# Pairwise bilinear products: two fp32r matmuls over 128 split rows become plain fp32 matmuls over two 64-row halves

## What was changed

W stays as it was loaded, with 8 pairs of each 16 in rows 0 to 63 and 8 in rows 64 to 127, and x is neither written twice nor split. A transpose takes 64 rows of the batch and two neighbouring entries of x (one column block of zeros stands ahead of the first entry), so that both row halves of x_t hold turned entries, shifted by one. A product is one plain fp32 matmul over the 64 rows of its half; the runs of the two halves of a fill alternate and write different PSUM banks. There are two copies of x_t, so that all entries of a tile are turned during the tile ahead of it. The ring has four chunks of 62 pairs, and a store takes 62 pairs. ScalarE and GpSimd take 7 fills of each tile. All of W and the second tile's x are loaded ahead of the first store.

```diff
-STORES = 16
+STORES = 8
 CHUNK = PAIRS // STORES
 RING = 4
 X_BUFS = 2
-DOUBLE_LEAD = 3
-W_GROUPS = (0, 2, 6, 12, 16, 20, 24, 28, FILLS - 1, FILLS)
-ROUND_LEAD, SPLIT_LEAD = 4, 3
-W_AFTER = (1, 3, 5, 7, 7)
-X_AFTER = 4
+X_ROW = (F + 1) * D
+HEAD = 17
+W_GROUPS = (0, 2, 5, 9, 13, 17, 21, 26, FILLS)
...
-STEADY = (products(0, 4) + [("own", (20, 28))] + products(4, 9) + [("own", (28, 32))] + products(9, 15)
-          + [("next", (0, 8))] + products(15, 24) + [("next", (8, 16))] + products(24, 27)
-          + [("next", (16, 20))] + products(27, 31))
-FIRST = ([("own", (0, 4))] + products(0, 3) + [("own", (4, 8))] + products(3, 7) + [("own", (8, 16))]
-         + products(7, 11) + [("own", (16, 20))] + products(11, 19)
-         + [("own", (20, 28))] + products(19, 22) + [("next", (0, 8))] + products(22, 25) + [("next", (8, 16))]
-         + products(25, 26) + [("own", (28, 32))] + products(26, 27) + [("next", (16, 20))] + products(27, 31))
-NEXT = [part for kind, part in STEADY if kind == "next"]
-W_LAST_IN = ("own", (28, 32))
+STEADY = (products(0, 12) + [("next", (0, 8))] + products(12, 16) + [("next", (8, 14))] + products(16, 20)
+          + [("next", (14, 20))] + products(20, 24) + [("next", (20, 26))] + products(24, 28)
+          + [("next", (26, 32))] + products(28, 31))
+FIRST = ([("own", (0, 8))] + products(0, 2) + [("own", (8, 16))] + products(2, 4) + [("own", (16, 24))]
+         + products(4, 6) + [("own", (24, 32))] + products(6, 12) + STEADY[12:])
 LAST = [fill for fill in STEADY if fill[0] != "next"]
 BODIES = (TILES - 2) // 2
 
 
-TO_SCALAR = (2, 6, 10, 14, 18, 22, 26, 28, 30)
-FIRST_TO_SCALAR = (3, 6, 9, 12, 15, 17, 19, 21, 23, 25, 28, 30)
+TO_SCALAR = (2, 6, 10, 14, 18, 22, 26)
...
+def parts_for(order, fill):
+
+
+    last_entry = max(LEFT[lo] + (lo // BANK_PAIRS % 2 == 0)
+                     for lo, _ in runs(fill * FILL, (fill + 1) * FILL, BANK_PAIRS))
+    made_in, kind = (FIRST, "own") if order is FIRST else (STEADY, "next")
+    places = [n for n, (k, part) in enumerate(made_in) if k == kind and part[0] <= last_entry]
+    return [(n % SLOTS, n // SLOTS + 1 - (0 if order is FIRST else len(STEADY) // SLOTS)) for n in places]
...
-        w_at = place
-        w_sb = sbuf("w_sb", [ROWS, PAIRS * D], fp32r)
-        xh_t = sbuf("xh_t", [ROWS, F, ROWS], fp32r)
-        xh_end = place
-        xl_t = sbuf("xl_t", [ROWS, F, ROWS], fp32r)
-        x_sb = sbuf("x_sb", [ROWS, X_BUFS, F * D], fp32)
+
+        w_sb = sbuf("w_sb", [ROWS, FILLS * PIECE], fp32)
+
+        x_t = sbuf("x_t", [ROWS, 2, F, ROWS], fp32)
+
+        x_sb = sbuf("x_sb", [ROWS, X_BUFS, X_ROW], fp32)
         ring = sbuf("ring", [ROWS, RING * CHUNK * D], fp32)
-        x_twice = sbuf("x_twice", [ROWS, 8, 2, D], fp32)
         ident = sbuf("ident", [ROWS, ROWS], fp32)
-
-
-        w_raw = sbuf("w_raw", [ROWS, (FILLS - 1) * PIECE], fp32, at=w_at + (PAIRS * D - (FILLS - 1) * PIECE) * 4)
-        w_raw_last = sbuf("w_raw_last", [ROWS, PIECE], fp32, at=xh_end - PIECE * 4)
         psum = ctx.enter_context(nc.psum_tensor("psum", [ROWS, SLOTS, FILL * D], fp32))
...
             def load_w(g):
                 lo, hi = W_GROUPS[g] * PIECE, W_GROUPS[g + 1] * PIECE
-                to = w_raw[:, lo:hi] if W_GROUPS[g] < FILLS - 1 else w_raw_last[:, :]
-                sp.dma_start(to, w[:, lo:hi]).then_inc(w_loaded[g], 16)
+                sp.dma_start(w_sb[:, lo:hi], w[:, lo:hi]).then_inc(w_loaded[g], 16)
...
+            sp.dma_start(x_sb[:, 0, D:(HEAD + 1) * D], x[0, :, 0:HEAD * D]).then_inc(x_head_loaded, 16)
             load_w(0)
-            sp.dma_start(x_sb[:, 0, head:], x[0, :, head:]).then_inc(x_loaded[0], 16)
-            for g in range(1, len(w_loaded) - len(W_AFTER)):
+            sp.dma_start(x_sb[:, 0, (HEAD + 1) * D:], x[0, :, HEAD * D:]).then_inc(x_loaded[0], 16)
+            for g in range(1, len(w_loaded)):
                 load_w(g)
-            for r in range(RING):
-                sp.sem_inc(stored[r], 16)
+            sp.dma_start(x_sb[:, 1, D:], x[1, :, :]).then_inc(x_loaded[1], 16)
             stores(FIRST, 0, -1)
...
         @block.tensor
         def _(pe):
-            def transposes(slot, part):
-
-                for at in range(part[1] - part[0]):
-                    last = nc.tensor.transpose(psum[:, slot, at * ROWS:(at + 1) * ROWS],
-                                               x_twice[:, at, :, :].rearrange("p a d -> p (a d)"), ident[:, :])
-                last.then_inc(filled, 1)
-
-            def multiply(slot, fill):
-
-                for lo, hi in runs(fill * FILL, (fill + 1) * FILL, BANK_PAIRS):
-                    nc.tensor.matmul(in_psum(slot, lo, hi), xh_t[:, LEFT[lo], :], w_sb[:, lo * D:hi * D],
-                                     start=True, stop=False)
-                    last = nc.tensor.matmul(in_psum(slot, lo, hi), xl_t[:, LEFT[lo], :], w_sb[:, lo * D:hi * D],
-                                            start=False, stop=True)
-                last.then_inc(filled, 1)
+            def transposes(slot, buf, part):
+                lo, hi = part
+                for at, e in enumerate(range(lo, hi)):
+                    for h in range(2):
+                        rows = slice(h * D, (h + 1) * D)
+                        to = h * PIECE + at * D
+                        turn = nc.tensor.transpose(psum[:, slot, to:to + D], x_sb[rows, buf, e * D:(e + 2) * D],
+                                                   ident[rows, rows])
+                        if e == hi - 1:
+                            turn.then_inc(filled[h], 1)
+
+            def multiply(slot, tile_parity, fill):
+                halves = [runs(fill * FILL + h * BANK_PAIRS, fill * FILL + (h + 1) * BANK_PAIRS, BANK_PAIRS)
+                          for h in range(2)]
+                for together in zip_longest(*halves):
+                    for h, run in enumerate(together):
+                        if run is None:
+                            continue
+                        lo, hi = run
+                        rows = slice(h * D, (h + 1) * D)
+                        col = (fill * BANK_PAIRS + lo % BANK_PAIRS) * D
+                        product = nc.tensor.matmul(in_psum(slot, lo, hi),
+                                                   x_t[rows, tile_parity, LEFT[lo] + 1 - h, :],
+                                                   w_sb[rows, col:col + (hi - lo) * D], start=True, stop=True)
+                        if hi % BANK_PAIRS == 0:
+                            product.then_inc(filled[h], 1)
 
             def fills(order, body, half):
-                split = -len(STEADY)
+                tile = half + 1
+                seen = [0 if order is FIRST else -len(STEADY)] * SLOTS
+
+                def wait_for_freed(slot, times):
+                    if times > seen[slot]:
+                        seen[slot] = times
+                        free_at = freed_at(order, body, half, times)
+                        pe.compute_val(free_at)
+                        pe.wait_ge(freed[slot], free_at)
+
                 for n, (kind, which) in enumerate(order):
                     slot = n % SLOTS
-                    free_at = freed_count(order, body, half, n)
-                    pe.compute_val(free_at)
-                    needed = split_needed(order, n)
-                    if needed is not None and needed > split:
-                        split = needed
-                        split_at = counted(order, body, half, parts_in(STEADY), parts_in(FIRST), split)
-                        pe.compute_val(split_at)
-                    else:
-                        needed = None
-                    if kind != "products":
-                        doubled_at = part_count(order, body, half, n)
-                        pe.compute_val(doubled_at)
-                        pe.wait_ge(x_doubled, doubled_at)
-                    elif order is FIRST:
-                        pe.wait_ge(w_split, which + 1)
-                    if needed is not None:
-                        pe.wait_ge(x_split, split_at)
-                    pe.wait_ge(freed[slot], free_at)
+                    wait_for_freed(slot, n // SLOTS)
                     if kind == "products":
-                        multiply(slot, which)
-                    else:
-                        transposes(slot, which)
-
-            for slot in range(SLOTS):
-                pe.sem_inc(freed[slot], 1)
+                        if order is FIRST and which in W_GROUPS:
+                            pe.wait_ge(w_loaded[W_GROUPS.index(which)], 16)
+                        for part_slot, times in parts_for(order, which):
+                            wait_for_freed(part_slot, times)
+                        multiply(slot, tile % 2, which)
+                        continue
+                    of = tile + (kind == "next")
+                    buf = of % X_BUFS
+                    if which[0] == 0:
+                        if order is FIRST and kind == "own":
```

(241 more changed lines are left out.)

1 line of the change is left out of this document (removed).

## The computation

```
# r_inputs: (2048, 32, 64) fp32, W: (496, 64, 64) fp32, y: (2048, 496, 64) fp32
idx_i, idx_j = np.triu_indices(32, k=1)          # 496 pairs i < j
vi = inputs[:, idx_i, :]
vj = inputs[:, idx_j, :]
vidots = jnp.einsum('bpd,pde->bpe', vi, W)
return vidots * vj
```

## Baseline

| | |
|---|---|
| median of 3 runs | 753.92 us |
| span of the profiled execution | 751.5 us |
| TensorE matmul busy | 636.6 us (85%) |
| VectorE busy | 561.9 us (75%) |
| ScalarE busy | 315.2 us (42%) |
| GpSimd busy | 381.5 us (51%) |
| data moved | 285 MB, mean 379 GB/s |
| stores of y | 256 of 992 KB |
| loads of x after the first tile | 15 of 1,024 KB |

### Its profile

The page is one execution under the profiler, slowest core; times in us unless marked ns, Lnnn a source line. Parts: engine busy times, 40 slices in busy tenths (PEclk is TensorE's granted clock), DMA queues, the critical chain, the costliest instruction groups (busy, mean ns, idle before and its releaser), DMA issues.

```text
span 751.5 us, 10853 instructions
## 1 busy us (share of the span) xinstructions
PE 636.6 (85%) x3392; PEld 528.3 (70%) x3392; DVE 561.9 (75%) x837; ACT 315.2 (42%) x374; POOL 381.5 (51%) x336
## 2 busy tenths in 40 slices
PE   4666588979798997979799897979899797979993
PEld 3445477767687786868688686868778686868763
DVE  5999867768686786869587676868678686858773
ACT  6766533524344352434344343434334243434421
POOL 0333453735457373645556463545637364555645
PEclk9875699999899899989999999999989998999997
DMA  7586289999999999999999999999999999999998
GB/s 289 208 331 259 122 304 422 391 389 413 360 423 379 417 397 400 426 373 422 379 427 380 420 417 383 426 378 427 372 421 399 401 425 378 421 373 426 416 418 369
DMA packets 40624, 285.15 MB, mean 379 GB/s; under 512 B 4513, under 2 KB 4641, under 8 KB 37921
## 3 DMA queue, kind: packets, MB, share of 16 engines
q1 hardware_dynamic: 40608, 284.97, 94.5%
HBM read 24.90 MB, written 260.05 MB: 379 GB/s over the span
## 4 chain that ended last, share of the span: by engine, by line
PE 36%; DMA 27%; POOL 15%; DVE 10%; issue 4%; ACT 4%; SPq 2%; POOLq 0%; ACTq 0%; DVEq 0%
DMA y<-ring 27%; PE psum L297 17%; PE psum L299 16%; POOL ring L476 15%; DVE w_sb L424 6%; DVE ring L452 3%; PE psum L290 3%; ACT ring L379 3%; SPq L262 1%; DMA x_sb<-x 1%; DVE xl_t L439 1%; SPq L250 1%; ACT xh_t L408 0%; ACT w_sb L351 0%; ACT x_twice L365 0%
## 5 line engine op out<-in xcount | busy, mean ns | idle before, releaser
L297 PE MATMUL psum<-w_sb,xh_t 128*128 128x512 f32 (+7 forms) x1440 | 506.3, 368 | 92.2 <-DVE ring L452 75.2
L476 POOL TENSOR_TENSOR ring<-ring,x_sb 128x128 f32<-128x128 f32 (+8 forms) x330 | 380.8, 1179 | 363.8 <-ACT ring L379 363.4
L452 DVE TENSOR_TENSOR ring<-psum,x_sb 128x256 f32<-128x256 f32 (+4 forms) x694 | 439.7, 686 | 155.4 <-DMA y<-ring 143.2
L299 PE MATMUL psum<-w_sb,xl_t 128*128 128x512 f32 (+7 forms) x1440 | 471.9, 354 | 0.0
L297 PEld LDWEIGHTS psum<-w_sb,xh_t 128*128 128x128 f32 x1440 | 291.0, 202 | 165.4 <-DVE ring L452 99.3
L379 ACT COPY ring<-psum 128x1024 f32<-128x1024 f32 (+1 forms) x149 | 149.3, 1003 | 388.1 <-PE psum L299 237.3
L299 PEld LDWEIGHTS psum<-w_sb,xl_t 128*128 128x128 f32 x1440 | 291.6, 202 | 22.8
L439 DVE TENSOR_TENSOR xl_t<-psum,xh_t 128x1024 fp32r<-128x1024 f32 (+1 forms) x81 | 80.4, 993 | 20.2 <-ACT xh_t L408 19.7
L290 PE MATMUL psum<-ident,x_twice 128*128 128x128 f32 x512 | 73.6, 283 | 11.6 <-ACT x_twice L365 8.5
L408 ACT CAST xh_t<-psum 128x1024 fp32r<-128x1024 f32 (+1 forms) x81 | 67.9, 839 | 28.9 <-PE psum L290 28.6
L290 PEld LDWEIGHTS psum<-ident,x_twice 128*128 128x128 f32 x512 | 60.1, 146 | 23.8 <-issue 14.6
(11 more groups left out here) (1 smaller groups left out, 0.1 us busy)
## 6 DMA issues: line engine op xcount, KB each, us to landing
y<-ring SPq DMA_DIRECT2D x256, 992.0 KB, 5.7
x_sb<-x SPq DMA_DIRECT2D x15, 1024.0 KB, 8.1
w_raw<-w SPq DMA_DIRECT2D x5, 1024.0 KB, 7.6
w_raw<-w SPq DMA_DIRECT2D x1, 1536.0 KB, 11.1
w_raw<-w SPq DMA_DIRECT2D x2, 512.0 KB, 4.9
x_sb<-x SPq DMA_DIRECT2D x1, 896.0 KB, 5.9
w_raw_last<-w SPq DMA_DIRECT2D x1, 256.0 KB, 5.9
x_sb<-x SPq DMA_DIRECT2D x1, 128.0 KB, 2.6
```

The costliest lines, as they stand in the source:

```text
L297: nc.tensor.matmul(in_psum(slot, lo, hi), xh_t[:, LEFT[lo], :], w_sb[:, lo * D:hi * D], start=True, stop=False)
L299: last = nc.tensor.matmul(in_psum(slot, lo, hi), xl_t[:, LEFT[lo], :], w_sb[:, lo * D:hi * D], start=False, stop=True)
L452: last = nc.vector.tensor_tensor(in_ring(lo, hi), in_psum(n % SLOTS, lo, hi), right_factors((half + 1) % X_BUFS, lo, hi), ALU.mult)
L476: last = nc.gpsimd.tensor_tensor(in_ring(lo, hi), in_ring(lo, hi), right_factors((half + 1) % X_BUFS, lo, hi), ALU.mult)
```

## Timing with the edit

New time over old: 0.9243, so faster.

| | before | after |
|---|---|---|
| median time | 753.67 us (751.74 to 756.5, 4 runs) | 697.63 us (696.87 to 698.76, 4 runs) |
| ratio, with its 95% interval | | 0.9243 (0.9213 to 0.9272) |
| span of the profiled execution | 751.5 us | 696.2 us |
| TensorE, VectorE, ScalarE, GpSimd busy | 636.6, 561.9, 315.2, 381.5 us | 550.3, 477.9, 181.8, 274.1 us |
| mean rate of the transfers | 379 GB/s | 410 GB/s |

The kernel became 56 us faster; the forecast was 800 us. The bytes moved are the same, 285 MB.

A forecast was written before the change was run, and what follows sets the result against it. Output transfers bound the kernel before; after the change TensorE would, at 39 + 6.5 + 3.3 = 49 us a tile. 16 x 49 = 784 us plus 16 us for first loads and last store made 800 us, between 705 and 870.

The forecast's parts named there:

- a partial overlap of the two row halves: TensorE's 512-column matmuls in each tile: the two halves overlap only partly, an estimated 1.37 times 28.5 us, 39 us.
- The cost of plain fp32: TensorE's products: a plain fp32 matmul over 64 rows was assumed to cost the same four partial products as before.
- The split of W: First 90 us: W is no longer rounded and split on ScalarE and VectorE, about 55 us less lost.
- The deeper ring and the larger stores: Output stores: larger stores alone move the same bytes; no gain was given for them, and the ring's depth was not mentioned.
- The strongest way to the other side: Full overlap: TensorE under 40 us a tile, transfers set 42.5 us, end about 710 us; faster by over 1%: 0.33.

## Looking back

### Why the prediction was wrong

**The step that failed: a partial overlap of the two row halves.** A tile is 128 batch rows, and its products are 31 fills of 1,024 columns in two PSUM banks; a record is one entry of TensorE in the trace. The forecast stretched their 28.5 us a tile by 1.37, to 39 us, since it held that TensorE works through a whole fp32 matmul of one half before the other's. The factor 1.37 came from no row. In the trace after, records of 512 columns of the two halves start 20 to 35 ns apart, and the next two 0.43 us later. A fill takes four such records, 0.86 us, where the kernel before took 0.92 us for its four fp32r matmuls. 31 fills make 27 us a tile, not 39. TensorE is busy 323 of 400 us in the steady part, 361 before, and the transfers, not TensorE, set the pace. One after the other, at the same 0.43 us a record, the products would take 53 us a tile. A kernel that made every product in one row half had no two records together and took 1,802 us, a fill 3.4 us in place of 0.86: one factor of two is the lost overlap, the other a pace of 0.853 us a record.

**Why the reasoning failed.** The order in the program was taken for the order of the work. The rows that it went by held only matmuls over all 128 rows, one start every 0.23 us. A plain fp32 matmul is two records, and the second one does not hold the other half up. Nor does TensorE keep to the order of whole matmuls. With the matmuls in blocks, the runs of two fills in one half and then those in the other, the kernel took 712.2 us instead of 697.6. There a 512-column matmul of half 1 started at 425.565 us, ahead of a 64-column one of half 0 that stands before it in the program and started at 426.311 us. So TensorE starts matmuls of a free half ahead of waiting ones of the other, within limits that were not measured. The Trainium skill ("TensorE: Matmul & The Clock Gate", The mechanism) describes a reorder window for weight loads, and matmuls that start and end strictly in program order; the first of these is not tested here, and the start at 425.565 us goes against the second. The Trainium skill ("TensorEngine Tiling (Array Packing)", Key Properties) says that different tiles of the array can load weights and multiply in parallel, and the starts 20 to 35 ns apart agree.

**The cost of plain fp32 was right.** It was taken as four partial products, each as dear as an fp32r pass. Each matmul is two records of 0.43 us for 512 columns, each close to twice the 0.23 us of one fp32r matmul. (The Trainium skill, "FP8 and Floating Point Precision", TensorE Precision Notes, counts four passes; two records at twice the time agree in the sum.)

**The split of W: right mechanism, a size too large. It is the main cause of the measured gain.** The forecast was 55 us less lost in the first tile. With the work of the split put back into the kernel after, it took 733.6 us, 36 us more. From 45 to 90 us VectorE was busy 43.92 of 45 us there, and the transfers ran at 181 GB/s, against 428. The 55 us do not follow from the rates either: the first 90 us before, at 262 and 234 GB/s, moved 14.3 MB less than the steady 407 GB/s would have, and that is 35 us.

**The deeper ring and the larger stores: missed.** The forecast let the stores move the same bytes and no more, and had no term for the ring. With stores of 31 pairs and a ring of half the bytes the kernel took 724.7 us, 27 us more; with the same small stores but a ring of full bytes 703.0 us. So 21.7 us come from the ring being twice as deep, and 5.4 us from the size of the store. The memory is that of the second part of W: W took 126,976 bytes a partition and takes 63,488, and the ring grew from 31,744 to 63,488. With the shallow ring VectorE waited 93.8 us for chunks between 220 and 620 us instead of 32.7, and the steady rate fell from 410 to 392 GB/s.

**The sum.** With the split and the shallow ring both back, and the matmuls still plain fp32 over 64 rows, the kernel took 758.8 us, 1.0046 (1.003 to 1.0063) of the kernel before. The two together account for 61 us, a little more than the whole gain of 56. What is left of the change gives no time by itself: that kernel moved 395 GB/s in the steady part against 403 before, and a little more in the first 131 us (38.6 against 36.2 MB). What the new matmuls give is that W can be used as loaded, and the memory.

**The strongest way to the other side came true.** It was written as a full overlap with the transfers setting 42.5 us a tile and an end at about 710 us. The transfers do set the pace, at 412 GB/s and 42 us a tile (17.3 MB). Its own terms, 16 tiles of 42.5 us and 16 us for the ends, make 696 us and not 710. That this lies so near the measured 697.6 is partly luck, since it rests on the ring: with half the ring and the small stores the same kernel took 724.7 us.

What stays open: why the transfers of a shallower ring run slower while their share of busy time reads 0.99; why the new form with the old ring and stores moves 392 GB/s in the steady part where the old form moved 403; and why the blocked order costs 2% with TensorE still idle 8% of the time.

### What to carry to other kernels

Before sizing a change of matmul form, ask what else the form forced: here the preparation of an operand held up the first tile, and its second copy took the memory of the output ring. When transfers are the bound, a ring twice as deep can be worth more than a store twice as large, 21.7 against 5.4 us, even where their busy share already reads 0.99 with the shallow ring. Two 64-row halves whose matmuls stand in turn and write different PSUM banks ran wholly side by side here; a pair of them in plain fp32 then took 0.86 us for 1,024 columns, against 0.92 us for the four fp32r matmuls over 128 rows.

### What was not expected of the hardware

With every product made from one row half, matmuls ran at half the pace through a whole run: 0.853 us for a record of 512 columns, against 0.43 us in the kernel that uses both, while the row of the granted clock showed 1.00. The use of one half is not the reason by itself. In the kernel with the blocked order half 0 ran alone between 421.805 and 422.234 us and kept the 0.43 us, and the transposes of the one-half kernel, which use both halves, were slow as well (0.107 against 0.062 us from start to start). That points to the lower of the clock's two levels for the whole run; why it stayed there, with TensorE busy 99% of the time, is open.

A clock row without any change in it is therefore to be checked against the distance of matmul starts. The trace of the one-half kernel holds no entry of the clock at all. In the kernel after, the first entry stands at 12.9 us; records of 512 columns start 0.85 us apart before it and 0.43 us apart from 13.36 us on, and the clock row shows 1.00 on both sides.
